# Similarities ahead of the transposes back on TensorE, rests of the blended pixels behind the mask on VectorE

**Profile.** One profiled execution on the slowest core, in us unless ns is written; L12 is line 12 of the kernel. 1 busy time (PEld: TensorE's weight loads), 2 busy tenths in 40 slices (PEclk: granted clock), 3 DMA queues, 4 the chain that ended last, 5 costly groups with the idle time before them and its releaser, 6 DMA issues. The chain is left out here.

```text
span 3845.0 us, 94598 instructions
## 1 busy us (share of the span) xinstructions
PE 3768.8 (98%) x26630; PEld 3420.2 (89%) x26630; DVE 3617.1 (94%) x9258; ACT 3131.6 (81%) x8217; POOL 2339.1 (61%) x2602
## 2 busy tenths in 40 slices
PE   8899999999999999999999999999999999999977
PEld 8899899999999999999999999999999999999855
DVE  6799999999999999999999999999999999999976
ACT  4588888888888888888888888888888888888877
POOL 0365766656666566666657666566665666666586
PEclk9999999999999999999999999999999999999999
DMA  4466766667666676666667666676666766666655
GB/s 135 141 219 205 223 214 215 218 208 226 215 214 219 211 224 215 214 218 214 220 207 224 216 216 217 210 222 214 216 217 213 222 214 216 218 215 219 199 185 176
DMA packets 378263, 807.43 MB, mean 210 GB/s; under 512 B 49712, under 2 KB 50304, under 8 KB 378240
## 3 DMA queue, kind: packets, MB, share of 16 engines
q1 hardware_dynamic: 279168, 537.28, 45.7%
q0 software_dynamic: 99072, 269.88, 21.0%
HBM read 537.22 MB, written 269.75 MB: 210 GB/s over the span
## 5 line engine op out<-in xcount | busy, mean ns | idle before, releaser
L296 POOL DMA_INDIRECT blend<-centre_table,rows x2048 | 2011.6, 982 | 578.4 <-issue 546.7
L510 PE MATMUL sim_ps<-class_t,stage 128*128 128x80 f32 x7936 | 954.9, 274 | 5.6 <-DVE found L434 3.5
L510 PEld LDWEIGHTS sim_ps<-class_t,stage 128*128 128x128 f32 x7936 | 930.1, 193 | 11.2 <-issue 5.9
L446 DVE SCALAR_TENSOR_TENSOR blend<-blend,alpha,image 128x256 f32<-128x256 f32 x2048 | 851.6, 475 | 30.2 <-ACT alpha L348 30.2
L536 PE MATMUL conv_ps<-y_hi,w_hi 128*128 128x512 f32 x2048 | 860.7, 420 | 9.2 <-ACT y_hi L332 9.2
L343 ACT ACTIVATE square<-blend 128x256 bf16<-128x256 f32 x2048 | 830.5, 422 | 20.3 <-DVE blend L413 20.1
L324 ACT ACTIVATE result<-conv_ps,bias 128x512 f32<-128x512 f32 x1024 | 648.6, 684 | 241.9 <-PE conv_ps L541 241.9
L536 PE MATMUL conv_ps<-y_hi,w_lo 128*128 128x512 f32 x2048 | 811.7, 396 | 0.0
L353 ACT ACTIVATE image<-xt_ps 128x1024 f32 (+1 forms) x495 | 509.1, 1028 | 343.8 <-PE xt_ps L522 341.9
L420 DVE TENSOR_TENSOR y_lo<-yt_ps,y_hi 128x512 fp32r<-128x512 f32 x1024 | 656.7, 683 | 2.0 <-ACT y_hi L332 2.0
L406 DVE TENSOR_TENSOR x_lo<-xt_ps,x_hi 128x1024 fp32r<-128x1024 f32 x495 | 606.2, 1225 | 54.2 <-ACT index L361 31.7
(11 more groups left out here) (60 smaller groups left out, 3811.6 us busy)
## 6 DMA issues: line engine op xcount, KB each, us to landing
out_dram<-result SPq DMA_DIRECT2D x512, 512.0 KB
stage<-in_x_dram SPq DMA_DIRECT2D x496, 512.0 KB, 4.7
blend<-centre_table,rows POOLq DMA_INDIRECT x2048
blend<-in_x_dram SPq DMA_DIRECT2D x16, 512.0 KB, 3.7
centre_table<-centre POOLq DMA_DIRECT2D x16, 80.0 KB, 2.0
blend<-in_L_conv_fc_w_dram SPq DMA_DIRECT2D x1, 256.0 KB, 2.9
blend<-in_L_conv_centroids_dram SPq DMA_DIRECT2D x1, 80.0 KB, 2.0
bias<-in_L_conv_fc_b_dram SPq DMA_DIRECT2D x1, 1.0 KB, 2.7
```

The lines of the kernel that those rows point to most:

```text
L296: pool.indirect_dma_start(blend[:, u, t, :], None, table, bass.IndirectOffsetOnAxis(rows[:, u, t:t + 1], 0)).then_inc(s_gather[u], 16)
L446: last = nc.vector.scalar_tensor_tensor(blend[:, slot, t], blend[:, slot, t], alpha[:, u % 2, t:t + 1], place[:, t], ALU.mult, ALU.add)
L510: last = nc.tensor.matmul(sim_ps[:, t, :], stage_of(b, u)[:, k, t * P:(t + 1) * P], class_t[:, k, :], start=(k == 0), stop=(k == KC - 1))
```

**Old kernel.**

| what | value |
|---|---|
| median of 3 runs | 3840.84 us (3838.77 to 3841.5) |
| the profiled execution's own time | 3846.93 us |
| its span in the trace | 3845.0 us |
| granted TensorE clock, mean | 0.997 |
| TensorE busy (matmuls) | 3768.8 us, 98% |
| weight loads busy | 3420.2 us, 89% |
| VectorE busy | 3617.1 us, 94% |
| ScalarE busy | 3131.6 us, 81% |
| GpSimd busy | 2339.1 us, 61% |
| DMA traffic | 807.43 MB, mean 210 GB/s |

**Computes.**

```python
sim = jnp.einsum('bchw,nc->bnhw', _l2_normalize(features, axis=1), _l2_normalize(centroids, axis=1))
idx = jnp.argmax(sim, axis=1)
mask = jax.nn.one_hot(idx, N, axis=1, dtype=features.dtype)
sum_x = jnp.einsum('bnhw,bchw->bnc', mask, features)
count = jnp.sum(mask, axis=(2, 3))[:, :, None]
cent = sum_x / jnp.maximum(count, 1.0)
delta = jnp.einsum('bnhw,bnc->bchw', mask, cent) - features
alpha = jnp.exp(-jnp.mean(jnp.square(delta), axis=1, keepdims=True))
x = features + alpha * delta
out = jnp.einsum('bchw,oc->bohw', x, fc_w[:, :, 0, 0]) + fc_b[None, :, None, None]
return jax.nn.relu(out)
```

**Modification.** In each step TensorE takes the similarities first, then (where an image closes) the sums, then the transposes back; before, the transposes back came first. VectorE makes `y_lo` behind the mask and the count of a closing image, not ahead of them. ScalarE makes the centres of a closing image ahead of `y_hi`. No instruction is added or removed.

```diff
--- before.py
+++ after.py
@@ -323,6 +323,12 @@
                         act.wait_ge(s_conv, done(n, OC) - OC + o + 1)
                         nc.scalar.activation(result[:, u % 2, o], conv_ps[:, o], ACT.Relu,
                                              bias=bias[:, o:o + 1]).then_inc(s_result, 1)
+                if closes(b, j, u):
+                    act.wait_ge(s_cchain, b * 2)
+
+                    if behind(b, j, u, BLOCKS + 1):
+                        act.wait_ge(s_table, landed(b - 2))
+                    nc.scalar.activation(centre[:, :], sum_ps[:, 0:C], ACT.Copy, scale=count[:, 1:2]).then_inc(s_centre, 1)
                 if live(b, j, u, CONV):
                     n = i - CONV
                     if behind(b, j, u, CONV + 1):
@@ -330,12 +336,6 @@
                     for k in range(KC):
                         act.wait_ge(s_yt, done(n, KC) - KC + k + 1)
                         nc.scalar.activation(y_hi[:, k], yt_ps[:, k], ACT.Copy).then_inc(s_y_hi, 1)
-                if closes(b, j, u):
-                    act.wait_ge(s_cchain, b * 2)
-
-                    if behind(b, j, u, BLOCKS + 1):
-                        act.wait_ge(s_table, landed(b - 2))
-                    nc.scalar.activation(centre[:, :], sum_ps[:, 0:C], ACT.Copy, scale=count[:, 1:2]).then_inc(s_centre, 1)
                 if live(b, j, u, BLEND):
                     n = i - BLEND
                     act.wait_ge(s_delta, done(n))
@@ -411,14 +411,6 @@
                     dve.wait_ge(s_gather[slot], landed(T * ((b * GROUPS + j) - RING_GROUPS + (u + 2) // U + 1) - 1))
                     dve.wait_ge(s_kept, done(n))
                     nc.vector.tensor_tensor(blend[:, slot], blend[:, slot], blended(b, j, u), ALU.subtract).then_inc(s_delta, 1)
-                if live(b, j, u, CONV):
-                    n = i - CONV
-                    if behind(b, j, u, CONV + 1):
-                        dve.wait_ge(s_conv, done(n - 1, OC))
-                    for k in range(KC):
-                        dve.wait_ge(s_y_hi, done(n, KC) - KC + k + 1)
-                        nc.vector.tensor_tensor(y_lo[:, k], yt_ps[:, k], y_hi[:, k].bitcast(FP32),
-                                                ALU.subtract).then_inc(s_y_lo, 1)
                 if closes(b, j, u):
 
                     dve.wait_ge(s_sum, done(i - 1))
@@ -437,6 +429,14 @@
                     if behind(b, j, u, 1):
                         dve.wait_ge(s_sum, done(i - 1))
                     nc.vector.tensor_tensor(mask[:, :, :], order[:, :, :], per_class(found[:, :, 0]), ALU.is_equal).then_inc(s_mask, 1)
+                if live(b, j, u, CONV):
+                    n = i - CONV
+                    if behind(b, j, u, CONV + 1):
+                        dve.wait_ge(s_conv, done(n - 1, OC))
+                    for k in range(KC):
+                        dve.wait_ge(s_y_hi, done(n, KC) - KC + k + 1)
+                        nc.vector.tensor_tensor(y_lo[:, k], yt_ps[:, k], y_hi[:, k].bitcast(FP32),
+                                                ALU.subtract).then_inc(s_y_lo, 1)
                 if live(b, j, u, BLEND):
                     n = i - BLEND
                     slot = (u + 2) % U
@@ -485,22 +485,6 @@
 
             def step(b, j, u):
                 i = nth(b, j, u)
-                if live(b, j, u, CONV):
-                    n = i - CONV
-                    pe.wait_ge(s_y, done(n))
-
-                    if behind(b, j, u, CONV + 1):
-                        pe.wait_ge(s_y_lo, done(n - 1, KC))
-                    else:
-
-                        pe.wait_ge(s_lo, done(i - 2))
-                    for k in range(KC):
-                        for t in range(T):
-                            last = nc.tensor.transpose(yt_ps[:, k, t * P:(t + 1) * P], blend[:, (u + 1) % U, t, k * P:(k + 1) * P],
-                                                       ident[:, :])
-                        last.then_inc(s_yt, 1)
-                if closes(b, j, u) and not alone(b, j, u):
-                    sums(b, j, u)
                 if live(b, j, u, 0):
                     pe.wait_ge(s_load[u], landed(b * GROUPS + j))
                     if behind(b, j, u, 1):
@@ -510,6 +494,22 @@
                             last = nc.tensor.matmul(sim_ps[:, t, :], stage_of(b, u)[:, k, t * P:(t + 1) * P], class_t[:, k, :],
                                                     start=(k == 0), stop=(k == KC - 1))
                     last.then_inc(s_sim, 1)
+                if closes(b, j, u) and not alone(b, j, u):
+                    sums(b, j, u)
+                if live(b, j, u, CONV):
+                    n = i - CONV
+                    pe.wait_ge(s_y, done(n))
+
+                    if behind(b, j, u, CONV + 1):
+                        pe.wait_ge(s_y_lo, done(n - 1, KC))
+                    else:
+
+                        pe.wait_ge(s_lo, done(i - 2))
+                    for k in range(KC):
+                        for t in range(T):
+                            last = nc.tensor.transpose(yt_ps[:, k, t * P:(t + 1) * P], blend[:, (u + 1) % U, t, k * P:(k + 1) * P],
+                                                       ident[:, :])
+                        last.then_inc(s_yt, 1)
                 if not alone(b, j, u) and not closes(b, j, u):
                     sums(b, j, u)
                 if live(b, j, u, 0):
```

More of the change, by code:

```diff
@@ L487, in step @@
                 i = nth(b, j, u)
+                if live(b, j, u, 0):
+                    pe.wait_ge(s_load[u], landed(b * GROUPS + j))
+                    if behind(b, j, u, 1):
+                        pe.wait_ge(s_found, done(i - 1))
+                    for t in range(T):
+                        for k in range(KC):
+                            last = nc.tensor.matmul(sim_ps[:, t, :], stage_of(b, u)[:, k, t * P:(t + 1) * P], class_t[:, k, :],
+                                                    start=(k == 0), stop=(k == KC - 1))
+                    last.then_inc(s_sim, 1)
+                if closes(b, j, u) and not alone(b, j, u):
+                    sums(b, j, u)
                 if live(b, j, u, CONV):
@@ L501, in step @@
                         last.then_inc(s_yt, 1)
-                if closes(b, j, u) and not alone(b, j, u):
-                    sums(b, j, u)
[L504 to L507, removed]
-                    for t in range(T):
-                        for k in range(KC):
-                            last = nc.tensor.matmul(sim_ps[:, t, :], stage_of(b, u)[:, k, t * P:(t + 1) * P], class_t[:, k, :],
-                                                    start=(k == 0), stop=(k == KC - 1))
-                    last.then_inc(s_sim, 1)
                 if not alone(b, j, u) and not closes(b, j, u):
```

**Outcome.** The kernel now needs 2.4% more time.

The changed kernel takes 3937.18 us (median of 5 runs, 3930.04 to 3941.53), the kernel before 3841.5 us (5 runs, 3838.77 to 3847.53). The ratio is 1.0243, with a 95% interval of 1.0231 to 1.0255: 95.7 us slower. The profiled execution of the changed kernel took 3937.18 us, and its span is 3935.3 us.

The account below looks back on a forecast made before the run. The prediction took TensorE to bound the steady part and the drain to be bound by GpSimd's gathers. 29 us of late loads less 13 us saved made 16 us more, about 3856 us, range 3828 to 3888 us.

Parts of the forecast that it names:

- 29 us of late loads: Inside images: one step in four, the load lands 0.24 us after the similarities want it; 29 us over some 119 groups.
- 13 us of waits saved: Image boundaries and drain: 12 us of the transposes' waits for the blend removed, and the drain about 1 us sooner.
- TensorE bounds the steady part, and only waits can come or go: Steady part: matmuls fill 98% of the span, a step takes 7.26 us; reordering alone gains nothing inside an image.
- The boundaries of images give back 12 us: Image boundaries: similarities first give the blend 1.7 us more; 10 of 16.5 us of waits return, 12 over all boundaries.
- The rests stay a microsecond ahead of the last matmuls: VectorE's rests in each step: about 2.4 us later than before, still a microsecond ahead of the last matmuls.
- The drain comes 1 us sooner: End of the kernel: the last centre no longer waits for the count behind the rests (1.28 us), about 1 us sooner.
- If the loads came sooner, the time would be about 3828 us: Strongest opposite case: late loads land a quarter of a microsecond sooner, leaving only the boundary gain; about 3828 us.

**Why the prediction was wrong.**

The main cause of the 95.7 us: with the similarities first in the step, the load of the pixels that they read isn't there in time, because SyncE issues it behind a store that waits for the result of the convolution just ended. With the load moved ahead of that store, the changed kernel took 3830.97 us instead of 3937.18 us; the same move in the kernel before gained nothing (3854.46 us, where that kernel took 3843.2 us in the same set of runs).

The forecast was 3856 us, from 29 us of late loads less 13 us of waits saved. Its direction was right, and so was its mechanism inside an image. The term for the late loads was too small, and at the boundaries of images, where a step loses most by them, the forecast had only a saving.

- *TensorE bounds the steady part, and only waits can come or go.* Nearly so. With the load moved ahead of the store in both kernels, the step inside an image was 7.233 us in the changed order and 7.260 us in the one before, so the new order was worth 0.03 us by itself.
- *The load lands 4.7 us after its issue, just in time in three steps of four and 0.24 us late in the fourth: 29 us.* This term was mis-sized. The one step of four in which SyncE's loop turns was late, as forecast, but took 7.61 us on the mean, 0.35 us more than the 7.26 us before; and a second one, forecast as just in time, took 7.36 us. Two things were left out. The weights were taken 0.12 us after a landing, not at it. And the 4.7 us were a median used as if it were a limit: with no slack, each load above it costs its excess, and none below it gives anything back. The loads of the kernel before took 4.2 to 6.1 us, and one step in each image, four ahead of the closing one, where they took 5.6 us in the median, grew from 7.36 to 8.10 us. That a wait isn't made up was nearly so: the step behind it took 7.10 us, 0.13 us less than one without waits. In sum the loss is 0.118 us a step inside images, 40 us in the 335 such steps from 400 to 3600 us, where 29 us in all had been forecast.
- *The boundaries of images give back 12 us.* This step failed, and was the larger error: it left the late loads out. The wait of the transposes back for the blend did vanish (16.5 us before), but the seven steps around each of 13 boundaries went from 7.385 to 7.928 us on the mean, 49 us more. In the closing step the sums now stand ahead of the transposes back and the centre ahead of `y_hi`, so that `y_hi` starts 1.23 us later in the step than inside an image, two thirds of it by the sums; the next result starts 1.60 us after the similarities began, the load behind it is issued at 3.69 us and takes 6.1 us, and one step lasts 9.91 us. The forecast had followed the load inside an image only. The saving itself shows once the loads are out of the way: with the load moved ahead of the store in both kernels, these steps took 7.523 us in the order before and 7.409 us in the changed one, 10 us less over the 91. There the waits for the blend to be saved were 29.6 us, and 19.6 us of waits of the convolution for the rests came in.
- *The rests stay a microsecond ahead of the last matmuls.* Inside images this held: with the load moved, the first of the two rests was done 0.86 us ahead of the weights of its matmuls (median), and none was waited for. At the boundaries it did not: 52 waits, one and two steps behind each closing step, came to 19.6 us.
- *The drain comes 1 us sooner.* From the end of the last centre to the end of the span it was 197.5 us before and 196.6 us in the changed kernel; this term was not tested by itself.
- *If the loads came sooner, the time would be about 3828 us.* That was given as the way to the other side, and is close to what was measured with the load moved, 3830.97 us. The agreement is in part luck. Against the kernel before, the gain came from inside the images (348 steps x 0.03 = 10 us in the stretch), where the forecast had none; at the boundaries the steps took 7.409 us against 7.385, as the moved load costs there (12.5 us in the order before) about what the new order saves.

The Trainium skill, page "DMA: Bandwidth & Descriptors", section "Rules for kernel authors", says to issue a DMA early, compute, and wait for its semaphore late. These runs agree: 106 us lay between loads issued behind the last result and loads issued as soon as their buffer was free. The section "Anatomy of one DMA — SWDGE (gpsimd) path" of that page, which follows transfers that GpSimd issues, says of the DMA engines that they wait on no semaphore: any such wait happens on the issuing sequencer, ahead of dispatch. The trace of the changed kernel agrees for SyncE, whose wait holds up what stands behind it: the load, whose own buffer was free, was issued 0.59 to 1.23 us after the store (median 0.71) in the steps from 400 to 3600 us, however late the store was.

**What to carry to other kernels.**

Before an instruction is moved forward, look up when its data were issued and landed, not only whether it waited. Before the change the loads landed 1.0 us (median) ahead of the similarities' first weights and showed next to no wait; the change moved the similarities 1.0 us forward in the step, and nothing was left. Take the spread of the landing times, not the median, by their place in the loop, and look at the worst step (here the image boundary) as well as the common one. In this kernel a store that waits for a late result holds up every load behind it in the same program, so a load whose buffer is free is worth moving ahead of it once its reader has been moved forward, but not before: the same move cost the kernel before 11 us.

**What the runs showed that was not expected.**

The same instructions in another order took 0.03 us less in each step (7.233 against 7.260 us, the load moved ahead of the store in both kernels). The starts of TensorE's matmuls show where. In the kernel before, the transposes back and what follows them:

```profile
2324.89 1.03 PE L499 MATMUL yt_ps<-ident,blend 128*128 128x128 f32 x8
2325.76 1.91 PE L510 MATMUL sim_ps<-class_t,stage 128*128 128x80 f32 x16
```

And in the changed kernel with the load moved:

```profile
2309.34 1.04 PE L556 MATMUL yt_ps<-ident,blend 128*128 128x128 f32 x8
2310.13 0.36 PE L518 MATMUL sum_bank<-x_hi,mask 128*80 128x258 f32 x1
```

The transposes back are followed after 0.79 us by the sums, where the similarities followed them after 0.87 us. Nearly all of that is lost again: the similarities take 1.74 us to the start of the next group instead of 1.71, and the sums 1.03 us instead of 1.00; the first part of the convolution takes 1.95 us instead of 1.96 (medians of the steps from 400 to 3600 us). The 0.03 us are what such small shifts leave, and why a group follows another sooner was not tried.

The load took 3.8 us to land (median of the half of the loads for which the trace has the landing) where it was issued well ahead of the store, and 4.7 us in the kernel before, where the store was issued 0.7 us ahead of it, both 512 KB. The write of the centres went the other way, from 2.0 to 3.8 us. The load also stands elsewhere in the step there, so what makes either difference is open.
